# Register loads for TensorE's expert items: two at a time ahead of each up-projection, in place of eight at every second step

### Which function is being tuned?

```python
x = _layernorm(x + _L0_attn_ref(x, L0_attn_W_qkv), axis=-1)      # x: (32, 256, 128)
x = _layernorm(x + _L0_ffn_ref(x, L0_ffn_gate_w, L0_ffn_w1, L0_ffn_w2, L0_ffn_w3), axis=-1)
...
# _L0_ffn_ref: E, K, D, H = 8, 2, 128, 256
scores = jax.nn.softmax(x @ gate_w.T, axis=-1)
top_scores, sel = jax.lax.top_k(scores, K)
...
h = jax.nn.silu(jax.lax.ragged_dot(x_sorted, w1, gs)) * jax.lax.ragged_dot(x_sorted, w3, gs)
return jax.lax.ragged_dot(h, w2, gs)      # times the token's score, summed over its two experts
```

### What does the change do?

In TensorE's loop over the items, one load of eight registers at every even step (the expert and column of four items) becomes a load of two registers ahead of each of the two items of every step. Two pairs of registers are used again and again in place of four. The waits, the products and all other engines' code are the same. The down-projection still takes its expert from the values that the load before the up-projection beside it brought.

```diff
-            items = [pe.alloc_register(f"item{k}_{what}") for k in range(4) for what in ("expert", "column")]
+            items = [pe.alloc_register(f"item{k}_{what}") for k in range(2) for what in ("expert", "column")]
             value = []
 
             def step2(m):
-                if m.half == 0 and m.valid(STEPS + 1):
-
-                    value[:] = load_values(pe, items, pe_tab[:].rearrange("o i j -> o (i j)")[
-                        0:1, bass.ds(m.number * 4, 8)], [TOP_EXPERT, TOP_BLOCK] * 4)
+                value[:] = [None] * 4
                 for k in range(2):
+                    if m.valid(STEPS + 1):
+                        value[2 * k:2 * k + 2] = load_values(
+                            pe, items[2 * k:2 * k + 2], pe_tab[:].rearrange("o i j -> o (i j)")[
+                                0:1, bass.ds(m.number * 4 + 2 * k, 2)], [TOP_EXPERT, TOP_BLOCK])
                     if m.valid(STEPS):
-                        up(m, k, value[4 * m.half + 2 * k + 1])
+                        up(m, k, value[2 * k + 1])
                     if k == 0 and (m + 2).valid(BLOCKS):
                         turn_block(m + 2)
                     if (m - 1).valid(STEPS):
                         if not m.valid(STEPS):
                             pe.wait_ge(gated_ready, ITEMS - 1 + k)
-                        down(m - 1, k, value[4 * m.half + 2 * k])
+                        down(m - 1, k, value[2 * k])
```

### Where does the old version spend its time?

One profiled execution on the slowest core, in us unless ns is written; L12 is line 12 of the kernel. 1 busy time (PEld: TensorE's weight loads), 2 busy tenths in 40 slices (PEclk: granted clock), 3 DMA queues, 4 the chain that ended last, 5 costly groups with the idle time before them and its releaser, 6 DMA issues.

```text
span 392.5 us, 10315 instructions
## 1 busy us (share of the span) xinstructions
PE 352.4 (90%) x2884; PEld 336.6 (86%) x2884; DVE 267.6 (68%) x1327; ACT 192.9 (49%) x658; POOL 238.7 (61%) x315
## 2 busy tenths in 40 slices
PE   6999999999998438999999998999999999999940
PEld 5899999999996428999999998898988999999930
DVE  3589999999999862554556665656566667676650
ACT  3777777777775113444545444444445444333310
POOL 2037577677676757772037777877877745546562
PEclk9999999999999557999999999999999999999995
DMA  2375222222221136776556666666666555665600
GB/s 74 98 217 148 71 79 78 76 75 84 73 70 39 50 90 199 240 247 218 194 199 230 223 231 204 216 220 210 213 220 212 208 212 215 222 222 215 217 28 20
DMA packets 41939, 62.39 MB, mean 159 GB/s; under 512 B 6168, under 2 KB 18848, under 8 KB 41888
## 3 DMA queue, kind: packets, MB, share of 16 engines
q1 hardware_dynamic: 35744, 48.45, 35.0%
q0 software_dynamic: 6144, 13.32, 12.2%
HBM read 12.10 MB, written 8.75 MB: 53 GB/s over the span
## 4 chain that ended last, share of the span: by engine, by line
PE 75%; POOL 8%; issue 7%; DVE 4%; ACT 3%; DMA 1%; DVEq 0%; POOLq 0%; ACTq 0%
PE bank L765 30%; PE bank L774 13%; PE bank L660 8%; PE bank L675 7%; POOL out_dram L491 4%; PE bank L650 4%; PE bank L668 4%; PE bank L644 4%; PE bank L639 2%; POOL rows_all L472 2%; PE bank L753 2%; POOL rows L452 1%; DMA rows_all<-rows,aim 1%; ACT rows_all L596 1%; ACT act L591 1%
## 5 line engine op out<-in xcount | busy, mean ns | idle before, releaser
L765 PE MATMUL bank<-xT_all,w_now 128*128 x1248 | 168.6, 279 | 6.4 <-DVE gated L1103 5.4
L765 PEld LDWEIGHTS bank<-xT_all,w_now 128*128 128x128 f32 x1248 | 153.6, 194 | 9.5 <-issue 9.4
L591 ACT ACTIVATE act<-bank 128x256 f32<-128x256 f32 x156 | 59.8, 383 | 128.4 <-PE bank L765 124.6
L1103 DVE TENSOR_TENSOR gated<-act,bank 128x256 f32<-128x256 f32 x156 | 64.7, 415 | 48.6 <-ACT act L591 47.2
L774 PE MATMUL bank<-w2s,gated 128*128 x624 | 95.2, 275 | 0.1
L452 POOL DMA_INDIRECT rows<-rows,place x64 | 63.4, 991 | 39.3 <-DVE rows L959 26.1
L774 PEld LDWEIGHTS bank<-w2s,gated 128*128 128x128 f32 x624 | 82.0, 192 | 0.3 <-issue 0.3
L491 POOL DMA_INDIRECT out_dram<-res,token x64 | 63.9, 998 | 28.0 <-DVE res L1130 13.6
L472 POOL DMA_INDIRECT rows_all<-rows,aim x64 | 62.4, 975 | 24.4 <-issue 14.4
L1112 DVE SCALAR_TENSOR_TENSOR rows_all<-bank,rows_all 128x128 f32 x156 | 53.9, 346 | 28.0 <-issue 27.1
L537 ACT ACTIVATE prob<-bank,nmax 128x256 f32<-128x256 f32 x64 | 29.7, 469 | 21.1 <-DVE nmax L845 21.1
(11 more groups left out here) (155 smaller groups left out, 475.7 us busy)
## 6 DMA issues: line engine op xcount, KB each, us to landing
w_now<-w SPq DMA_DIRECT2D x156, 256.0 KB
xv<-in_L_attn_x_dram SPq DMA_DIRECT2D x32, 128.0 KB, 2.3
w<-in_L_ffn_w_dram SPq DMA_DIRECT2D x2, 1024.0 KB
w2s<-in_L_ffn_w_dram SPq DMA_DIRECT2D x2, 512.0 KB
rows<-rows,place POOLq DMA_INDIRECT x64
rows_all<-rows,aim POOLq DMA_INDIRECT x64, 3.1
out_dram<-res,token POOLq DMA_INDIRECT x64, 2.6
w_in<-in_L_attn_W_qkv_dram SPq DMA_DIRECT2D x1, 192.0 KB
```

Of the source, the lines that this page charges most:

```text
L591: act.activation(act1[:, k], h_ps[k][:, 0:HC * P], ACT.Silu).then_inc(act_ready, 1)
L765: ins = pe.matmul(h_ps[k][:, c * P:(c + 1) * P], w_now[:, slot, c * P:(c + 1) * P], xT_flat[:, bass.ds(column, P)], start=True, stop=True)
L1103: ve.tensor_tensor(gated[:, 2 * m.half + k], act1[:, k], h_ps[k][:, HC * P:2 * HC * P], ALU.mult)\
```

### What were the times without the change?

| what | value |
|---|---|
| time of the profiled execution | 394.22 us |
| its span | 392.5 us |
| PE (matmul) busy | 352.4 us, 90% |
| PEld (weight load) busy | 336.6 us, 86% |
| VectorE busy | 267.6 us, 68% |
| GpSimd (POOL) busy | 238.7 us, 61% |
| ScalarE busy | 192.9 us, 49% |
| `up`, L765: 1248 matmuls | 168.6 us busy, mean 279 ns |
| idle of PE just before them | 6.4 us, 5.4 of it ended by VectorE's `gated` (L1103) |
| chain that ended last, largest share | PE L765, 30% of the span |

### What was predicted before the run?

The prediction took TensorE to set the pace in the busy stretch and GpSimd in the middle one. It added about 0.3 us for second items to 394.69 us, giving 395.0 us, between 392.6 and 398.6.

### Faster or slower?

Run time went up by 10.5%.

The changed kernel took 436.43 us (median of four runs, 436.09 to 436.94) against 395.03 us before the change (median of four): 1.105 times as long, 95% interval 1.1025 to 1.1077. The forecast was 395.0 us, within 392.6 to 398.6.

The account below looks back on a forecast made before the run.

Parts of the forecast that it names:

- the price of this load: At each item on TensorE: a new load of two registers should cost about 0.15 us.
- GpSimd's pace: In the middle stretch, 240 to 270 us: GpSimd, busy 23.63 us in 30 operations plus issue gaps, decides the time.
- a load stops the sequencer, and not the array while the array has work queued: In TensorE's busy stretch: the loads of eight are all hidden, with no array time to be won back.
- The size given for the load of eight: At even steps' first items on TensorE: lead falls from 0.68 to 0.10 us, so eight loads cost about 0.58 us.
- two registers cost a quarter of eight: On TensorE: some 0.07 us per register from the load of eight, so about 0.15 us for two.
- 0.24 us of lead to spend: At TensorE's second items: 0.24 us of lead, 0.10 us enough, so 0 to 0.05 us lost per step.
- some 30 to 40 steps: Steps that TensorE paces: only these could lose, 0 to 2 us in all; nothing else moves.
- The way to the other side: At second items: 0.3 us per load, each 0.15 us late, 35 steps, 5 us, giving 400 us; slower had chance 0.16.
- the first item could pay: At TensorE's first items: the new load of about 0.15 us can be paid out of 0.68 us of lead.

### Why was the prediction wrong?

The main cause of the 41 us is that TensorE's second item of each step now has a register load between the block transposition's wait for ScalarE and its own up-projection, in a loop that each step goes through once; the load takes 0.82 us, and the step is 2.82 us plus the load, 3.64 us in place of 2.98 us (from 180 to 330 us). With that load alone moved ahead of the transposition and the first item's down-projection, and nothing else changed, the kernel took 395.1 us. With it alone added to the kernel before, it took 435.55 us. The step of the forecast that failed is the price of this load, put at 0.15 us: it was 0.82 us, and 0.16 us more of register arithmetic and issue came with it. With a price that large, GpSimd's pace no longer hid the loss in the middle of the run.

1. **That a load stops the sequencer, and not the array while the array has work queued,** held. The load of eight of the earlier trace rows, in the kernel before, and the arithmetic that comes next on the sequencer's queue (L368):

```profile
L367 PEldq TENSOR_LOAD <-pe_tab x1: 588/588/588, 188.2 to 188.2; - x1
```

```profile
L368 PEldq FUSED_REGOPS  x1: 150/150/150, 188.8 to 188.8; - x1
```

   The load runs from 188.16 to 188.75, and the queue has no row in that time. The array's weight loads go on through it, one every 0.11 us:

```profile
188.05 0.97 PEld L765 LDWEIGHTS bank<-xT_all,w_now 128*128 128x128 f32 x8
188.95 0.53 PEld L774 LDWEIGHTS bank<-w2s,gated 128*128 128x128 f32 x4
```

   All five loads of the 30 us in which PE is busy throughout are like this in size:

```profile
L367 PEldq TENSOR_LOAD <-pe_tab x5: 588/593/622, 182.6 to 204.9; - x5
```

   In the changed kernel the load from 255.07 to 255.88 outlasted what was queued, as the weight loads ended at 255.68, and the next started after 0.55 us of idle time. Moved ahead of the transposition and the first item's down-projection, the second item's load cost nothing (395.1 us). The size given for the load of eight, 0.58 us, fits the 0.588 us of this one; but that is among the shortest, with a median of 0.70 us and 1.11 us at the most from 180 to 330 us.

2. **That two registers cost a quarter of eight, 0.15 us,** failed, and it is the main mistake. It divided one load, read from a lead, by its registers and took the time to have no other part. Loads of two took 0.82 us in this place and 0.53 us at the least; loads of four 0.33 to 0.75 us. The trace of the kernel before already had other sizes to compare, but all of four or eight (SyncE's of four from 0.295 us, VectorE's of eight from 0.593 us), and the shortest of those do scale.

3. **That the second item had 0.24 us of lead to spend, of which 0.10 us was enough,** held: the lead was read about right, and the load is several times as long. In the kernel before, ScalarE's `normalise`, the sequencer's next arithmetic (L774), the second item's arithmetic and its weight loads (L765) stand so, in the timeline and by line:

```profile
186.91 0.49 ACT L596 ACTIVATE rows_all<-rows_all 128x128 f32<-128x128 f32 x1
```

```profile
L774 PEldq FUSED_REGOPS  x2: 37/44/51, 187.4 to 187.6; - x2
...
L765 PEldq FUSED_REGOPS  x1: 37/37/37, 187.8 to 187.8; - x1
```

```profile
188.05 0.97 PEld L765 LDWEIGHTS bank<-xT_all,w_now 128*128 128x128 f32 x8
```

   The sequencer went on at 187.4, as `normalise` ended at 187.40. The median from the end of `normalise` to that arithmetic is 0.047 us in both kernels. So TensorE's sequencer was already held by ScalarE once a step, and ScalarE by TensorE's second up-projection. This loop can be added up from medians of 180 to 210 us: 2.13 us from a second item's first weight load to the end of the next `normalise`, 0.40 us to the next second item's arithmetic, and 0.09 us to its weight load, as in the changed kernel, where nothing else holds it up. That is 2.62 us, against 2.79 us of PE's own work in a step, and the 0.17 us between them are the lead that could be spent (0.26 us in the median less the 0.09 us; the forecast had 0.14 us). In the changed kernel the 0.40 us are 0.56 us and the load's 0.81 us, so 0.97 us came into the loop. The lead took up 0.17 us of it, and 0.80 us was left: the step in that stretch went from 2.79 to 3.59 us. Nothing of it is made good later, since the next wait moves by the same amount.

4. **That only some 30 to 40 steps, those that TensorE paces, could lose,** failed for the same reason of size. GpSimd's pace in the middle stretch was 6.2 us for two steps (the gaps of PE stood at 248.10 and 254.28), 3.09 us each; at 3.64 us it waits. So 0.55 us a step was lost there too, and the loss came in nearly all of the 62 steps that have a transposition.

5. **The way to the other side that was named,** a load dearer than its registers, with a chance of 0.16 for a slower kernel, was right in its effect but mis-sized: it put 0.3 us on the load, 0.15 us on each of 35 steps and 400 us on the kernel. By the same reckoning 0.97 us would give 0.83 us a step, 29 us over 35 steps; the steps grew by 0.68 us on average, 62 times.

6. **That the first item could pay** held: one load of four ahead of each first item took 394.73 us. Behind the last transposition, where no wait for `normalise` is left, the second item's loads (0.56 us in the median) cost nothing either. Busy time in the changed kernel, PE first:

```profile
380.00:410.00 30.00, 29.96 (x268) 29.77 (x267) 20.79 (x77) 9.68 (x35) 15.94 (x24) 1.00 0.60 219
```

### What carries over to other kernels?

Here a register load was free where the work already queued for the array outlasted it, and the number of loads didn't matter: with 79 the kernel took 394.73 us and with 158 it took 395.1 us, against 394.67 us with 40. So put a load right behind a long run of issued work and ahead of the next wait for another engine. Before a lead is spent, look for what released the sequencer: if that is an engine that waits for this one's output, the two form a loop, and what goes beyond the lead can be paid in each step, here 0.80 us of the 0.97 us that came in. Take the price of a small load from a load of that size, not from a larger one divided: a quarter of eight gave 0.15 us for a load that took 0.82 us.

### What did the runs show of the hardware?

Loads of fewer registers were not always the shorter ones. On TensorE's queue, from 180 to 330 us, two took 0.53 to 1.0 us, four 0.33 to 0.75 us, eight 0.59 to 1.11 us, and six 0.81 to 0.90 us ahead of first items but 1.7 to 2.4 us ahead of second ones. VectorE's loads of eight took 0.59 to 0.74 us and SyncE's of four 0.30 us in the median, in the same stretch of the kernel before. An up-projection's matmuls overlap in the records: each took 279 ns in the mean, while 271 matmuls filled 30 us, 0.11 us apart, in the same kernel (from 180 to 210 us).

What sets the time of a load of two is open. Its offset is not it: read from rows padded to four numbers, at offsets that are all multiples of four, loads of two still took 0.81 us. Writing the same registers again doesn't by itself make a load long, since a load of four into the same four registers at every step took 0.33 us. Why loads of four took 0.33 us there, but about 0.6 us in the median at first and second items alike in the kernel with padded rows, stays open. So does why six took about 2 us ahead of second items. Behind the last transposition, where no wait for `normalise` is left, they still took 1.82 us in the median against 0.91 us for first items, so the wait alone is not the reason. Their offsets, which are no multiples of four there, go together with the place and were not tried apart.
